# Loops over pairs of sequences in a one-core transformer block, written out for every engine

## The chip, the cores and the metric

One core of a Trainium2 chip runs one program for five engines: TensorE (PE, with PEld for its weight loads), VectorE (DVE), ScalarE (ACT), GpSimd (POOL) and SyncE (SP, which here only issues DMAs). The metric is the device time of one execution in microseconds, as the median of three runs.

## What is computed

The reference normalises 32 sequences of 256 tokens with 128 channels, and adds to the input a windowed attention of 16 heads and a feed-forward block with one expert of 16 for each token, beside a shared one:

```python
xn = _layernorm(x, axis=-1)
# attention: heads of 8 channels, a query sees its last 32 keys
scores = jnp.einsum('bhqd,bhkd->bhqk', Q, K) / scale
scores = jnp.where(allowed[None, None], scores, -jnp.inf)
attn = jax.nn.softmax(scores, axis=-1)
out = jnp.einsum('bhqk,bhkd->bhqd', attn, V)
...
# feed-forward: top-1 router, silu-gated experts, and a shared gated block
gate_up = jnp.einsum('eth,ehf->etf', masked_inputs, gate_up_proj)
expert_out = jnp.einsum('etf,efh->eth', up * jax.nn.silu(gate), down_proj)
shared = jax.nn.silu(x @ w_gate.T) * (x @ w_up.T) @ w_down.T
x = x + attention(xn) + shared + expert_out.sum(axis=0)
```

## The kernel before

The work has three stages. The first, up to about 88 us, loads `x`, normalises it, transposes it and computes the router's logits. The second is attention with the shared feed-forward block. The third, from about 586 us, takes the tokens that were sorted by expert in 80 tiles and scatters the results onto the output.

The change concerns the second stage. It handles 32 sequences (a "batch" in the code, `n` from 0 to 31) in 16 pairs (`i` from 0 to 15). A batch has 16 steps `j`. In a step PE makes the second scores of two heads (L790), ACT takes their exponential into `probs` (L640), and PE multiplies these by the values two steps later (`add_values`, L811). In between, by fixed tables of steps, stands all other work: the first scores of the batch after next (L777) with their maxima on DVE (L1117), the projections of q and k (L750), of v (L756), the shared block's gate and up (L763), the turn of the attention's result (L822, L829), the sum that goes back to the residual (L838, L841), and the transposition of the maxima (L851, once in a batch, at step 10). The order on each engine is written by hand and every dependence is a semaphore that counts up.

SP brings in for each pair the transposed input (L386) and, for each batch, six DMAs of 128 KB (L398) that copy `parts`, three bf16 pieces of q and three of k, into one of four `stack` buffers. ACT may overwrite `parts` for the pair after next only when those copies have landed (`take_qk`, L607).

The pairs are run by `over_pairs` on PE, ACT, DVE and SP. Pairs 0 and 1 are written out, pairs 2 to 13 are a hardware loop of six turns with two pairs (four batches) in the body, and pairs 14 and 15 are written out again. The engine's own loop register gives the turn, so every semaphore target in the body is a register: `Step.wait` (L139) adds the turn's share to the target by a register instruction ahead of the waiting one. `Count.enter` and `leave` do the same for DVE's own chain. `pass_wait` is a semaphore increment that stands between two waits on SP and PE. POOL has no such loop. It is written out, before and after.

The two lines at the loop's head and the register sum behind each wait are these:

```python
with eng.Fori(0, 6) as turn:
    for i in (2, 3):
        emit(i, Step(turn * 2))
```

The branch at the end of the body belongs to the loop's line, L346, in the profile.

Of the kernel before, what the change touches and what calls it, by code (L numbers as in the profile page):

```python
# [123 lines left out]
SHARED_PER_PAIR = 16  # L124


class Step:


    def __init__(self, ahead=None):  # L130
        self.ahead = ahead

    def value(self, at_ref, per_pair):
        return at_ref if self.ahead is None else at_ref + self.ahead * per_pair

    def wait(self, eng, sem, at_ref, per_pair):

        if self.ahead is not None or at_ref > 0:
            eng.wait_ge(sem, self.value(at_ref, per_pair))  # L139


class Count:


    def __init__(self, eng, sem):
        self.eng, self.sem, self.n, self.extra = eng, sem, 0, None

    def link(self, ins):

        ins.then_inc(self.sem, 1)  # L150
        self.n += 1
        self.eng.wait_ge(self.sem, self.n if self.extra is None else self.extra + self.n)
# [8 lines left out]

    def enter(self, turn, per_turn):
        self.extra, self.start, self.per_turn = turn * per_turn, self.n, per_turn

    def leave(self, turns):
        assert self.n - self.start == self.per_turn, (self.n - self.start, self.per_turn)
        self.n, self.extra = self.start + turns * self.per_turn, None


def build(nc, x, wq, bq, wk, bk, wv, bv, wo, bo, wr, wgu, wdn, wg, wu, wd, cst, mask_q, mask_k, tok, out):  # L170
    ctx = ExitStack()
    with ctx:
# [107 lines left out]
        prepared, waits_passed = sem("prepared"), sem("waits_passed")  # L280
# [34 lines left out]
        def wait_last(eng, sems, uses, step):  # L315

            last = {}
            for use in uses:
                if use in SHARED:
                    b = SHARED[use] % 2  # L320
                    last[b] = max(last.get(b, 0), SHARED[use] // 2 + 1)
            for b, at in last.items():
                step.wait(eng, sems[b], at, SHARED_PER_PAIR // 2)

# [17 lines left out]
        def over_pairs(eng, emit, count=None, per_turn=0):  # L342

            for i in (0, 1):
                emit(i, Step())
            with eng.Fori(0, 6) as turn:  # L346
                if count:
                    count.enter(turn, per_turn)
                for i in (2, 3):
                    emit(i, Step(turn * 2))  # L350
            if count:
                count.leave(6)
            for i in (14, 15):
                emit(i, Step())
# [5 lines left out]

        def pass_wait(eng):

            eng.sem_inc(waits_passed, 1)
# [7 lines left out]
        def _(sp):  # L371
# [8 lines left out]
            def load_xnT(i, step):  # L380

                if i >= 2:
                    shared_wait_out(sp, [("up", i - 2, 1)], step)
                    pass_wait(sp)
                src = xnT_dram[i] if step.ahead is None else xnT_dram[bass.ds(step.ahead + i, 1), :, :].rearrange("a p n -> (a p) n")
                sp.dma_start(xnT[i % 2][:, :], src).then_inc(xnT_loaded[i % 2], 16)  # L386

            def stack_parts(n, step):

                i, half = n // 2, (n % 2) * SEQ  # L390
                step.wait(sp, parts_made, 2 * i + 2, 2)
                pass_wait(sp)
                if n >= SLOTS:
                    step.wait(sp, second_out, ITEMS * (n - SLOTS + 1), 2 * ITEMS)
                    pass_wait(sp)
                for row, q_part, k_part in zip(PART_ROWS, Q_PARTS, K_PARTS):
                    both = parts_of(n // 2 if step.ahead is None else 1)[:, q_part:3 + k_part + 1:3 + k_part - q_part, half:half + SEQ]
# [7 lines left out]
            def store_rest(i, step):  # L405

                step.wait(sp, bo_added, i + 1, 1)
                if step.ahead is None:
                    sp.dma_start(out_by_chunk[i], x_res[:, i * PT:i * PT + PT, :]).then_inc(out_stored, 16)
                else:  # L410
                    pass_wait(sp)
                    sp.dma_start(out_by_chunk[bass.ds(step.ahead + i, 1), :, :, :].rearrange("a p k d -> (a p) k d"),
                                 x_res[:, bass.ds(step.ahead * PT + i * PT, PT), :]).then_inc(out_stored, 16)

            plain = Step()
# [26 lines left out]
            over_pairs(sp, pair)  # L442
# [21 lines left out]
        def _(pool):  # L464
# [23 lines left out]
            plain = Step()  # L488
# [70 lines left out]
        def _(act):  # L559
# [21 lines left out]
            def take_xnT(c):  # L581
# [4 lines left out]
                if c in (2, 3):  # L586
                    wait_last(act, shared_out, [("q", c - 2, 0), ("k", c - 2, 0)], Step())
# [9 lines left out]
            def take_qk(what, i, step):  # L597

                b = shared_wait_out(act, [(what, i, 0)], step)
                if what == "q":  # L600

                    step.wait(act, parts_made, 2 * i, 2)
                    if i >= 2:
                        for n in (2 * i - 2, 2 * i - 1):
                            step.wait(act, stack_loaded[n % SLOTS], 96 * (n // SLOTS + 1), 48)
                full, part, scale, bias = (q32, 0, DH**-0.5, bqs) if what == "q" else (k32, 3, 1.0, bk_sb)
                act.activation(parts_of(i if step.ahead is None else 1)[:, part, :], shared_bank[b][:, :], ACT.Identity, bias=bias[:, :], scale=scale)  # L607
                act.activation(full[:, :], shared_bank[b][:, :], ACT.Identity, bias=bias[:, :], scale=scale).then_inc(shared_used[b], 1)  # L608

            def take_max(n, step):  # L610
                b = shared_wait_out(act, [("max", n, 0)], step)

                step.wait(act, max_loaded, 16 * n, 32)
                act.activation(maxT[:, :], shared_bank[b][0:3 * HEADS, 0:SEQ // 2].bitcast(BF16), ACT.Copy).then_inc(shared_used[b], 1)

            def take_att(n, step):

                step.wait(act, att_added, QUADS * (n + 1), 2 * QUADS)
# [15 lines left out]
            def batch(n, i, step):  # L634
                for j in range(ITEMS):

                    width = K_ITEM[item(j)[1]][2]
                    step.wait(act, second_out, ITEMS * n + j + 1, 2 * ITEMS)
                    step.wait(act, att_added, QUADS * n + j // 2 - 1, 2 * QUADS)
# [23 lines left out]
            plain = Step()  # L663
# [23 lines left out]
            over_pairs(act, pair)  # L687
# [33 lines left out]
        def _(pe):  # L721
# [20 lines left out]
            def project_first(what, i):  # L742
                b = shared_open(pe, (what, i, 0), Step())
# [3 lines left out]
            def project(what, i, step):  # L747
                b = shared_open(pe, (what, i, 0), step)
                step.wait(pe, xnT_loaded[i % 2], 16 * (i // 2 + 1), 8)
# [16 lines left out]
            def first_scores(n, unit, step):  # L766
                side, half = divmod(unit, 2)
                if unit == 0:
                    step.wait(pe, stack_loaded[n % SLOTS], 96 * (n // SLOTS + 1), 48)

                step.wait(pe, max_taken, UNITS * n + unit - 1, 2 * UNITS)
# [529 lines left out]
```

## Time and profile before

| | us |
|---|---|
| median of 3 runs | 747.2 |
| lowest, highest | 745.56, 748.89 |
| the profiled execution, whole | 750.24 |
| its span, first to last instruction | 748.4 |
| PE busy in it | 624.5 |
| PEld, DVE, ACT, POOL busy | 410.1, 395.9, 388.8, 311.4 |

The profile is of one execution. Its whole time is 3.0 us over the median. Busy times of engines overlap, so they don't add up to the span. "Issue" as what ended an idle time means that the engine waited for no semaphore that the profile shows.

### The profile page before, as it was taken

The page shows a single profiled execution, that of the slowest core. Times are in us where ns is not written, and L with a number is a line of the kernel's source. Part 1 is how long each engine was busy: PE and PEld are TensorE (multiplying, and loading weights), DVE is VectorE, ACT ScalarE, POOL GpSimd, SP SyncE. Part 2 cuts the span into 40 slices and gives each one's busy share as a digit, 9 for nine tenths or more (in the row PEclk, how much of TensorE's full clock was granted, in tenths as well). Part 3 has the DMA queues.
Part 4 walks back from the last instruction along what each step waited for, and adds up shares of the span by engine and source line. Part 5 has one row for each costly group of instructions (what it writes and reads, how often), then busy time and mean ns, then how long its engine had stood idle before and what let it go on. Part 6 is the DMA issues. An engine that isn't in the chain of part 4 may idle for free.

```text
span 748.4 us, 24847 instructions
## 1 busy us (share of the span) xinstructions
PE 624.5 (83%) x9044; PEld 410.1 (55%) x9044; DVE 395.9 (53%) x1000; ACT 388.8 (52%) x1042; POOL 311.4 (42%) x351
## 2 busy tenths in 40 slices
PE   3768869889769996995997799699999899999970
PEld 2657526556446655563664566455755566665540
DVE  4671667966436552662645366355641366665540
ACT  3665244556436563663654466366557355555530
POOL 4653000148704241450523123043030388888885
PEclk9855679999889998997999899899999899999995
DMA  9553288255552643545264243433513155555530
GB/s 257 170 127 114 57 185 191 50 108 110 151 108 66 120 119 60 135 107 107 73 128 111 44 101 72 93 67 75 102 41 74 20 72 73 71 67 70 70 38 0
DMA packets 113457, 71.23 MB, mean 95 GB/s; under 512 B 9728, under 2 KB 106624, under 8 KB 113344
## 3 DMA queue, kind: packets, MB, share of 16 engines
q1 hardware_dynamic: 82512, 43.69, 27.9%
q0 software_dynamic: 15696, 15.10, 12.0%
q10 hardware_dynamic: 15136, 10.78, 5.5%
q8 instruction: 89, 1.46, 0.8%
q14 instruction: 24, 0.20, 0.1%
HBM read 21.26 MB, written 23.36 MB: 60 GB/s over the span
## 4 chain that ended last, share of the span: by engine, by line
PE 48%; issue 9%; DMA 9%; DVE 5%; POOL 3%; ACT 2%; SPq 2%; POOLq 0%; ACTq 0%; DVEq 0%
PE bank L811 8%; PE bank L790 8%; PE bank L763 7%; PE bank L959 6%; DMA stack<-parts 4%; DMA out<-stack 4%; PE bank L841 3%; PE bank L777 3%; PE bank L948 3%; POOL out L550 3%; SPq L398 2%; PE bank L838 2%; PE bank L756 2%; PE bank L941 1%; DVE neg_max L1117 1%
## 5 line engine op out<-in xcount | busy, mean ns | idle before, releaser
L640 ACT ACTIVATE probs<-bank 128x320 f32<-128x320 f32 (+1 forms) x512 | 194.6, 411 | 180.2 <-PE bank L790 175.1
L790 PE MATMUL bank<-stack 123*128 123x160 bf16 (+1 forms) x1024 | 137.0, 234 | 49.8 <-issue 32.4
L520 POOL TENSOR_TENSOR x_res<-x_res,bo_sb 128x512 f32<-128x512 f32 x16 | 21.3, 1329 | 327.4 <-DVE x_res L1148 327.4
L790 PEld LDWEIGHTS bank<-stack 123*128 123x128 bf16 x1024 | 78.5, 100 | 144.0 <-issue 80.5
L1117 DVE TENSOR_REDUCE neg_max<-bank 128x8 f32<-128x512 f32 x128 | 87.6, 688 | 109.8 <-PE bank L777 106.6
L550 POOL DMA_INDIRECT out<-stack x80 | 124.5, 1556 | 27.1 <-issue 17.1
L811 PE MATMUL bank<-probs,v_sb 128*18 128x160 f32 (+1 forms) x2048 | 116.9, 300 | 3.6 <-issue 3.5
L959 PE MATMUL bank<-gu_sb,stack 128*128 x160 | 82.8, 600 | 0.2 <-ACT stack L696 0.2
L512 POOL DMA_INDIRECT sorted_keep<-send,slot x64 | 67.1, 1049 | 27.5 <-issue 14.6
L777 PE MATMUL bank<-stack 120*32 120x64 bf16 x4096 | 62.6, 201 | 1.9 <-issue 1.1
L777 PEld LDWEIGHTS bank<-stack 120*32 120x32 bf16 x4096 | 59.5, 101 | 6.7 <-issue 1.6
L704 ACT ACTIVATE stack<-bank 128x256 f32<-128x256 f32 x80 | 30.7, 384 | 48.0 <-PE bank L959 48.0
L811 PEld LDWEIGHTS bank<-probs,v_sb 128*18 128x18 f32 x2048 | 35.0, 97 | 35.9 <-issue 7.3
L1227 DVE SCALAR_TENSOR_TENSOR stack<-stack,bank 128x256 f32<-128x256 f32 x80 | 33.4, 418 | 32.4 <-ACT stack L704 32.3
L948 PE MATMUL bank<-dn_sb,stack 128*128 x320 | 50.1, 279 | 0.1
L941 PEld LDWEIGHTS bank<-cst_sb,stack 128*128 128x128 f32 x160 | 18.2, 140 | 53.2 <-DVE stack L1230 52.2
L1003 DVE TENSOR_TENSOR q<-q,parts 128x512 f32<-128x512 f32 x15 | 10.4, 696 | 64.5 <-ACT q L608 64.5
L1155 DVE SCALAR_TENSOR_TENSOR gated<-th,bank 128x512 f32<-128x512 f32 x32 | 21.8, 682 | 40.3 <-ACT th L632 36.5
L948 PEld LDWEIGHTS bank<-dn_sb,stack 128*128 128x128 f32 x320 | 41.8, 190 | 0.6 <-issue 0.3
L841 PE MATMUL bank<-wd_sb,hT 128*128 128x128 f32 x256 | 39.9, 280 | 0.0
L763 PE MATMUL bank<-xnT,wg_sb 128*128 128x512 f32 x64 | 38.1, 680 | 1.4 <-DVE x_res L1148 1.4
L763 PE MATMUL bank<-xnT,wu_sb 128*128 128x512 f32 x64 | 38.1, 678 | 0.0
(131 smaller groups left out, 1005.9 us busy)
## 6 DMA issues: line engine op xcount, KB each, us to landing
stack<-parts SPq DMA_DIRECT2D x180, 128.0 KB
sorted_keep<-blank ACTq DMA_DIRECT2D x10, 528.0 KB, 8.2
stack<-sorted_keep SPq DMA_DIRECT2D x80, 66.0 KB, 2.0
x_res<-in_x SPq DMA_DIRECT2D x16, 256.0 KB, 5.0
xnT_keep<-dn_sb ACTq DMA_DIRECT2D x16, 256.0 KB, 3.3
xnT<-xnT_keep SPq DMA_DIRECT2D x16, 256.0 KB
gu_sb<-in_wgu POOLq DMA_DIRECT2D x16, 256.0 KB
out<-x_res SPq DMA_DIRECT2D x15, 256.0 KB, 6.2
```

Of the source, the lines that this page charges most:

```text
L512: nc.gpsimd.indirect_dma_start(sorted_dram, bass.IndirectOffsetOnAxis(slot[:, t:t + 1].bitcast(U32), 0), send[:, b, k, :], None, bounds_ch ...
L550: nc.gpsimd.indirect_dma_start(out, bass.IndirectOffsetOnAxis(ring[:, s % RING, D:D + 1].bitcast(U32), 0), e_y[:, s % 8, :], None, bounds_ ...
L640: act.activation(probs[:, j % 4, :, 0:width], second_bank[j % 2][:, :].rearrange("p (u w) -> p u w", u=2)[:, :, 0:width], ACT.Exp).then_in ...
L763: nc.tensor.matmul(shared_bank[b][:, :], w[:, f * P:(f + 1) * P], xnT[i % 2][:, :], start=True, stop=True).then_inc(shared_out[b], 1)
L777: last = nc.tensor.matmul(first_bank[unit % 2][blk * WINDOW:(blk + 1) * WINDOW, k * BAND:(k + 1) * BAND], stack[n % SLOTS][0:ROWS_Q, h, 0, ...
L790: last = nc.tensor.matmul(second_bank[j % 2][:, u * 256:u * 256 + width], stack[n % SLOTS][0:ROWS_K, h, 1, k0:k0 + P], stack[n % SLOTS][0: ...
L811: last = nc.tensor.matmul(att_bank[n % 2][row:row + 2 * (DH + 1), col:col + width], values[:, place * (DH + 1):(place + 2) * (DH + 1)], pr ...
L841: last = nc.tensor.matmul(into, hT[:, i % 2, f, at:at + P], wd_sb[:, f * D:(f + 1) * D], start=False, stop=(f == 1))
L948: last = nc.tensor.matmul(shared_bank[s % 2][:, 0:D], e_hT[:, s % 2, f * P:(f + 1) * P], dn_sb[:, bass.ds(experts[s] * (2 * D) + f * D, D) ...
L959: nc.tensor.matmul(first_bank[s % 2][:, :], rowT[:, s % 2, :], gu_sb[:, bass.ds(experts[s] * (2 * F), 2 * F)], start=True, stop=True).then ...
L1117: nc.vector.tensor_reduce(neg_max[:, n % 2, side, GROUPS * half:GROUPS * (half + 1)], first_bank[unit % 2][:, :].rearrange("p (h w) -> p h ...
L1227: nc.vector.scalar_tensor_tensor(e_gated[:, s % 2, :], e_th[:, s % 2, :], 1.0, first_bank[s % 2][:, 0:F], ALU.add, ALU.mult).then_inc(e_ga ...
```

## The change

All 16 pairs are written out on PE, ACT, DVE and SP. All targets of waits are constants, so the register sums, the branch, `Count.enter`, `Count.leave` and `pass_wait` are gone, and the DMAs of L386 and L412 have fixed addresses. What each engine computes, and in which order, stays. Its core:

```diff
-    def wait(self, eng, sem, at_ref, per_pair):
-
-        if self.ahead is not None or at_ref > 0:
-            eng.wait_ge(sem, self.value(at_ref, per_pair))
+    def wait(self, eng, sem, at):
+
+        if at > 0:
+            eng.wait_ge(sem, at)
...
-        def over_pairs(eng, emit, count=None, per_turn=0):
-
-            for i in (0, 1):
-                emit(i, Step())
-            with eng.Fori(0, 6) as turn:
-                if count:
-                    count.enter(turn, per_turn)
-                for i in (2, 3):
-                    emit(i, Step(turn * 2))
-            if count:
-                count.leave(6)
-            for i in (14, 15):
-                emit(i, Step())
+        def over_pairs(emit):
+
+            for i in range(PAIRS):
+                emit(i, plain)
...
-        def pass_wait(eng):
-
-            eng.sem_inc(waits_passed, 1)
...
                 if i >= 2:
                     shared_wait_out(sp, [("up", i - 2, 1)], step)
-                    pass_wait(sp)
-                src = xnT_dram[i] if step.ahead is None else xnT_dram[bass.ds(step.ahead + i, 1), :, :].rearrange("a p n -> (a p) n")
+                src = xnT_dram[i]
                 sp.dma_start(xnT[i % 2][:, :], src).then_inc(xnT_loaded[i % 2], 16)
```

In the built programs PE has 8,764 instructions before, 2,146 of them in the loop's body (a matmul of fp32 counted as the four that the trace shows, one of bf16 as two), and 18,990 after. Written the same way, what PE executes is 19,496 before. ACT goes from 1,239 to 2,014 instructions, DVE from 999 to 1,407, SP from 257 to 393. POOL stays at 524.

On PE, before, the body ends with the last step of an odd batch and the branch. These are the last rows of the body and then its first, which the branch goes back to (`stack` is one of the four buffers, `bank` a PSUM bank):

```order
L763 MATMUL bank<-xnT,wu_sb 128x512
L139 REGISTER_ALU
L790 MATMUL bank<-stack 128x128 x2
L139 REGISTER_ALU
L790 MATMUL bank<-stack 128x128 x2
L811 MATMUL bank<-probs,v_sb 18x160 x4
L346 REGISTER_ALU
L346 COMPARE_AND_BRANCH
```

```order
L346 ISA
L139 REGISTER_ALU
L790 MATMUL bank<-stack 128x160 x2
L139 REGISTER_ALU
L790 MATMUL bank<-stack 128x160 x2
L811 MATMUL bank<-probs,v_sb 18x128 x4
L139 ISA x2
L777 MATMUL bank<-stack 32x64 x32
```

The same place on PE in the changed kernel, from the end of batch 7 into batch 8 (L728 is the old L763, L755 the old L790, L776 the old L811, L742 the old L777):

```order
L728 MATMUL bank<-xnT,wu_sb 128x512
L755 MATMUL bank<-stack 128x128 x4
L776 MATMUL bank<-probs,v_sb 18x160 x4
L755 MATMUL bank<-stack 128x160 x4
L776 MATMUL bank<-probs,v_sb 18x128 x4
L742 MATMUL bank<-stack 32x64 x32
```

The branch and the register instructions are gone, and the matmuls stand in the same order.

On ACT, the end of the body and then its head before:

```order
L139 REGISTER_ALU
L640 ACTIVATE probs<-bank 128x320
L139 REGISTER_ALU x2
L640 ACTIVATE probs<-bank 128x2x128 x2
L346 REGISTER_ALU
L346 COMPARE_AND_BRANCH
```

```order
L346 ISA
L139 ISA
L640 ACTIVATE probs<-bank 128x320
L139 REGISTER_ALU
L640 ACTIVATE probs<-bank 128x320
```

The same place on ACT now (L606 is the old L640, L586 the old L620):

```order
L606 ACTIVATE probs<-bank 128x320 x2
L606 ACTIVATE probs<-bank 128x2x128 x2
L606 ACTIVATE probs<-bank 128x320 x2
L586 ACTIVATE att<-bank 128x512
```

Here too only the loop's own instructions are gone.

## Rows read from the trace of the kernel before

**Rows 1.** Waits, whole span: engine line waited for: us in total, times, longest us.

```profile
ACT probs L640 <- PE bank L790: 175.1, 223, 8.1
...
PE bank L790 <- issue: 32.4, 5, 7.8
...
ACT parts L607 <- DMA stack<-parts: 15.0, 6, 5.7
```

**Rows 2.** The loop's line L346: durations ns min/median/max, first and last start.

```profile
L346 PEldq COMPARE_BRANCH  x6: 79/3348/3387, 216.3 to 534.1; - x6
...
L346 DVEq COMPARE_BRANCH  x6: 50/56/67, 216.7 to 534.5; - x6
...
L346 ACTq COMPARE_BRANCH  x6: 40/45/58, 216.9 to 534.7; - x6
```

**Rows 3.** The same line from 534.0 to 534.5 us, the last turn's end.

```profile
L346 PEldq COMPARE_BRANCH  x1: 79/79/79, 534.1 to 534.1; - x1
```

**Rows 4.** Timeline 216 to 224 us: start us, us, engine line op tiles [idle before].

```profile
216.62 0.47 PE L811 MATMUL bank<-probs,v_sb 128*18 128x160 f32 x8
...
219.91 0.10 PEld L790 LDWEIGHTS bank<-stack 123*128 123x128 bf16 x1 [3.15 <-issue]
223.09 0.69 PE L790 MATMUL bank<-stack 123*128 123x160 bf16 x4 [6.00 <-issue]
```

**Rows 5.** DMA queues, first from 217.1 to 219.9 us, then from 219.95 to 223.1.

```profile
q8 instruction: 1, 0.02, 2.0%
```

```profile
q8 instruction: 1, 0.02, 2.1%
```

**Rows 6.** The page, part 3: packets, MB and share of the instruction queues.

```profile
q8 instruction: 89, 1.46, 0.8%
q14 instruction: 24, 0.20, 0.1%
```

**Rows 7.** Windows behind the first gap: busy time by engine, PEclk, DMA share, GB/s.

```profile
223.10:226.60 3.50, 3.50 (x60) 2.73 (x63) 1.18 (x3) 1.78 (x5) 0.00 (x0) 0.50 0.62 100
226.60:230.00 3.40, 3.40 (x112) 2.96 (x108) 2.47 (x6) 1.48 (x5) 0.00 (x0) 1.00 0.04 7
```

**Rows 8.** Timeline of PE: step 0 and step 10 (L851) of batches 8, 20, 10.

```profile
232.67 0.29 PE L851 MATMUL bank<-ident_bf,max_parts 128*48 128x128 bf16 x2
```

```profile
415.45 0.69 PE L790 MATMUL bank<-stack 123*128 123x160 bf16 x4 [6.37 <-issue]
...
425.99 0.29 PE L851 MATMUL bank<-ident_bf,max_parts 128*48 128x128 bf16 x2
```

```profile
251.58 0.59 PE L790 MATMUL bank<-stack 123*128 123x160 bf16 x4
...
259.82 0.29 PE L851 MATMUL bank<-ident_bf,max_parts 128*48 128x128 bf16 x2
```

**Rows 9.** Timeline of PE: L829 to L851, batch 27 in the loop, 29 written out.

```profile
527.24 0.41 PE L829 MATMUL bank<-cst_sb,att_n 128*128 128x128 f32 x2 [0.37 <-DVE att_n L1139]
530.68 0.29 PE L851 MATMUL bank<-ident_bf,max_parts 128*48 128x128 bf16 x2
```

```profile
553.29 0.41 PE L829 MATMUL bank<-cst_sb,att_n 128*128 128x128 f32 x2 [0.17 <-DVE att_n L1139]
556.74 0.29 PE L851 MATMUL bank<-ident_bf,max_parts 128*48 128x128 bf16 x2
```

**Rows 10.** Timeline of ACT: q taken in batches 6, 20 and 26.

```profile
199.13 0.69 ACT L607 ACTIVATE parts<-bank,bqs 128x512 bf16<-128x512 f32 x1 [5.04 <-DMA stack<-parts]
```

```profile
428.29 0.69 ACT L607 ACTIVATE parts<-bank,bqs 128x512 bf16<-128x512 f32 x1 [0.60 <-PE bank L750]
```

```profile
518.88 0.69 ACT L607 ACTIVATE parts<-bank,bqs 128x512 bf16<-128x512 f32 x1 [1.30 <-DMA stack<-parts]
```

**Rows 11.** Timeline of PE: gaps inside batch 10 (in the loop) and 28 (written out).

```profile
261.87 0.46 PE L811 MATMUL bank<-probs,v_sb 128*18 128x160 f32 x7 [1.29 <-issue]
```

```profile
544.32 0.41 PE L811 MATMUL bank<-probs,v_sb 128*18 128x128 f32 x8 [1.57 <-issue]
```

More of the change, by code:

```diff
@@ L322, in wait_last @@
             for b, at in last.items():
-                step.wait(eng, sems[b], at, SHARED_PER_PAIR // 2)
+                step.wait(eng, sems[b], at)
         def shared_wait_out(eng, uses, step):
@@ L405, in store_rest @@
             def store_rest(i, step):
[L407 to L415, printed above, removed]
+                step.wait(sp, bo_added, i + 1)
+                sp.dma_start(out_by_chunk[i], x_res[:, i * PT:i * PT + PT, :]).then_inc(out_stored, 16)
             for i in (0, 1):
@@ L685, in pair @@
                 batch(2 * i + 1, i, step)
-            over_pairs(act, pair)
+            over_pairs(pair)
             take_att(BATCHES - 1, plain)
@@ L748, in project @@
                 b = shared_open(pe, (what, i, 0), step)
-                step.wait(pe, xnT_loaded[i % 2], 16 * (i // 2 + 1), 8)
+                step.wait(pe, xnT_loaded[i % 2], 16 * (i // 2 + 1))
                 nc.tensor.matmul(shared_bank[b][:, :], (wq_sb if what == "q" else wk_sb)[:, :], xnT[i % 2][:, :],
@@ L768, in first_scores @@
                 if unit == 0:
[L769 to L771 removed]
+                    step.wait(pe, stack_loaded[n % SLOTS], 96 * (n // SLOTS + 1))
+                step.wait(pe, max_taken, UNITS * n + unit - 1)
                 for k in range(GROUPS):
@@ L785, in second_scores @@
                 if j == 0:
-                    step.wait(pe, max_loaded, 16 * (n + 1), 32)
-                step.wait(pe, exp_done, ITEMS * n + j - 1, 2 * ITEMS)
+                    step.wait(pe, max_loaded, 16 * (n + 1))
+                step.wait(pe, exp_done, ITEMS * n + j - 1)
                 for u in range(2):
@@ L798, in add_values @@
                 (_, q0, width), i = K_ITEM[side], n // 2
-                step.wait(pe, exp_done, ITEMS * n + 2 * quad + 2, 2 * ITEMS)
+                step.wait(pe, exp_done, ITEMS * n + 2 * quad + 2)
                 if quad == 0:
@@ L802, in add_values @@
                         shared_wait_used(pe, [("v", i, 0), ("v", i, 1)], step)
-                    step.wait(pe, att_taken, n - 1, 2)
+                    step.wait(pe, att_taken, n - 1)
                 for u in range(4):
@@ L818, in turn @@
                 b = shared_open(pe, ("turn", n, 0), step)
-                step.wait(pe, att_taken, n + 1, 2)
+                step.wait(pe, att_taken, n + 1)
                 for qt in range(2):
@@ L845, in turn_max @@
             def turn_max(n, step):
-                step.wait(pe, max_split, n + 1, 2)
+                step.wait(pe, max_split, n + 1)
                 b = shared_open(pe, ("max", n, 0), step)
-                pass_wait(pe)
                 view = shared_bank[b][:, :].bitcast(BF16)
@@ L994, in take_stats @@
                 last.then_inc(moments_done, 1)
-            plain = Step()
             def split(i, step):
-                parts = parts_of(i if step.ahead is None else 1)
+                parts = parts_of(i)
                 for k, full in enumerate((q32, k32)):
@@ L1121, in split_max @@
             def split_max(n, step):
-                step.wait(dve, max_taken, UNITS * (n + 1), 2 * UNITS)
+                step.wait(dve, max_taken, UNITS * (n + 1))
                 wait_last(dve, shared_out, [("max", n - 1, 0)], step)
@@ L1137, in normalise @@
                 nc.vector.reciprocal(recip[:, :, :], heads[:, :, :, DH]).then_inc(recip_done, 1)
-                step.wait(dve, recip_done, n + 1, 2)
+                step.wait(dve, recip_done, n + 1)
                 nc.vector.tensor_tensor(att_n[:, :, :].rearrange("p q (g s d) -> p (q g) s d", s=2, d=DH), heads[:, :, :, 0:DH],
@@ L1151, in take_gate @@
                 b = shared_wait_out(dve, [("gate", i, f)], step)
-                step.wait(dve, tanh_done, 2 * i + f + 1, 2)
+                step.wait(dve, tanh_done, 2 * i + f + 1)
                 shared_wait_used(dve, [("up", i + f - 1, 1 - f)], step)
@@ L1217, in pair @@
                 batch(2 * i + 1, i, step)
-            over_pairs(dve, pair, own, 2 * (2 * 3 + 4))
+            over_pairs(pair)
             normalise(BATCHES - 1, plain)
```

58 lines of the change are left out of this document (22 added, 36 removed).

## The prediction

> **What bounds the kernel now.** I read the waits first. ACT, DVE and POOL wait mostly for PE, ACT alone 175.1 us for the second scores [rows 1], so in attention PE sets the pace, and what counts is the time in which PE does nothing. One line stands out there: PE idles before L790 five times, 32.4 us in all and up to 7.8 us at once, and no semaphore ends it [rows 1]. The loop has six turns, so its branch goes back five times.
>
> The loop's own line settles where this is. PE's compare-and-branch takes 3348 ns in the median and 79 ns in one case [rows 2], and that one is the last turn's, where the program falls through [rows 3]. On ACT and DVE the same branch takes 40 to 67 ns whether it goes back or not [rows 2]. The timeline around the first return shows what follows. PE's last group of matmuls starts at 216.62 and takes 0.47. Then one weight load is issued at 219.91, and the next matmul at 223.09, 6.00 us after the last one ended [rows 4]. So there are two stops, one of about 2.8 us at the branch and one of about 3.1 us a few instructions into the body. In each of the two stretches exactly one packet of the queue for instructions moves [rows 5]. I read this as two blocks of code, fetched one after the other: the block that holds the body's head, and, once PE reaches its end, the next. The 89 packets of q8 carry 1.46 MB, 16.4 KB each [rows 6]. PE executes 19,496 instructions, and its body of 2,146 is far longer than what one such packet can hold, while ACT's and DVE's bodies are 255 and 142 instructions and their branches find their code in place.
>
> The Trainium skill says of this (Runtime: NRT & Kernel Launch, Instruction fetch mechanics) that code comes in blocks of 16 KiB, 256 instructions, of which PE holds 2048, and that a taken branch whose target isn't held waits for a fetch. By that rule the body of 2,146 just misses being held. The trace agrees as to the wait, with its 3348 ns. How much PE holds, no row here shows.
>
> **The change part by part.** All of it is counted against the profiled execution, 750.24 us.
>
> *The five returns.* They go, with their two stops each: 32.4 us [rows 1]. Nothing takes their place on PE. The instruction that follows the branch is a second-scores matmul whose inputs are there, since the same step in the middle of the body, batch 10's at 251.58, has no gap before it [rows 8]. In straight code the next block comes in while the current one runs: of the 89 packets [rows 6] only ten fall to the stops, and hardly any of the others shows up as a gap.
>
> *The clock behind them.* After each stop PE's granted clock is 0.50 for a while. It is 0.50 from 223.1 to 226.6 although PE is busy all the time, and 1.00 again after [rows 7], which is 1.2 and then 2.4 GHz. To price this I take a distance that is the same work in every even batch, from the first matmul of step 0 to L851. Batch 10, which follows no stop, takes 259.82 - 251.58 = 8.24 us [rows 8]. Batch 8, behind the first stop, takes 232.67 - 223.09 = 9.58 us [rows 4, 8], and batch 20 takes 425.99 - 415.45 = 10.54 us [rows 8]. These are the smallest and the largest of the five, 1.34 and 2.30 over. The middle of the two, 1.8, times five is 9.1 us. It goes with the stops, since no other long gap of PE lies between 216 and 578 us.
>
> *The register sums.* 92 of them stand in PE's body, and more on ACT and DVE. One might hope for time from these. I compare the same stretch, L829 to L851, in the loop and written out: 530.68 - 527.24 = 3.44 us in batch 27, and 556.74 - 553.29 = 3.45 us in batch 29 [rows 9]. They hide behind matmuls and exponentials that are under way. I count nothing, with bounds of 1 us either way. `pass_wait` is an increment between two waits, and the fixed addresses spare SP a few register instructions in a turn of 63 us; I put both into the same bounds.
>
> *What the stops covered.* While PE stood still, SP went on copying `parts` for the next batches. Now PE and ACT arrive six microseconds earlier at the step where ACT may overwrite `parts`. In batch 20, behind a stop, ACT waits there for PE alone [rows 10]. In batch 26, without one, it waits 1.30 us and for the copies [rows 10], some 0.7 more. The five like batch 26 wait between 0.6 and 1.3, and batch 6, the first of the kind, stands apart with 5.04 us [rows 10]. So behind each of the five places where the stop goes I expect a wait 0 to 0.7 longer, 0.4 each, and 5 x 0.4 = 2.0 us are given back. For the range I keep 0 and one case like batch 6.
>
> *Code for the straight stream.* A fetch can be late in straight code too. Batch 10 has a gap of 1.29 us that no semaphore explains, batch 28 one of 1.57 us outside the loop [rows 11], and two more of this kind stand between batch 4 and batch 31. Both shown fall into a stretch in which the copies of `parts` are running. The changed program brings in about as many blocks, so there are about as many chances. I count nothing, and 4 us either way for the range, three more or three fewer such gaps.
>
> ACT, DVE and SP now stream code that they held before, 2,014 instead of 1,239 instructions on ACT, 1,407 instead of 999 on DVE, 393 instead of 257 on SP. The second instruction queue moved 24 packets, 0.20 MB [rows 6], which I take as theirs and POOL's, since these four programs of 3,019 instructions in all fit it (some 126 instructions each). The changed ones have 4,338, so about 34 packets, ten more. In the written-out batches on both sides of the loop these engines stream too, and the stretch of rows 9 doesn't suffer. Cost nothing.
>
> *The sum.* 32.4 + 9.1 - 2.0 = 39.5 us. 750.24 - 39.5 = 710.7 for a profiled execution. Before stood 3.0 over its median, so the median should be 747.2 - 39.5 = 707.7, rounded to **708 us**. The third stage starts when PE is through with attention and has its own pace, so it shifts as a whole.
>
> **The rivals.**
>
> *The copies of `parts` take the stops' place.* Every pair moves the same bytes in less time. If all five places turned into batch 6's, each would cost 5.04 us in place of 0.60 and one clock dip of 1.8, so 6.2, together 31 against the 2 counted: 747.2 - 41.5 + 31 = 737. With one or two of them it is 712 to 718. For it speaks batch 6, against it the five later batches in the middle of a turn, which wait at most 1.30 [rows 10]. Chance 0.12, most of it for one or two.
>
> *The straight stream stumbles more often.* If a late fetch of 1.3 us came once in each of 24 batches, 31 us would be lost, and 737 results too. Against it stands that four such gaps are all there is in 28 batches. Chance 0.05.
>
> *Slower: code that was held must now come in for ACT, DVE and SP.* Their ten additional packets could each stop the pipeline as PE's second stop does, for 3.1 us, with the clock dip of 1.8 behind it, 4.9 each. All ten would cost 49 us, and 747.2 - 41.5 + 49 = 755. From nine exposed fetches on, this eats all that is won. It needs prefetch to fail on these engines, and the batches written out before show no such stop. Chance 0.02.
>
> *It doesn't do what it should.* The gap could belong to the place, the end of four batches, and not to the branch: then the time stays at 747. Against it stands the last turn's end, with the same work around it and 79 ns [rows 3]. Chance 0.03. The Trainium skill has a rule that leads to the same end (Advanced Engine Details and Errata, Control Flow Timing): a compare-and-branch takes about 108 ns. By that, five would give 0.5 us and leave the time at 747. The trace agrees for the branches that fall through or find their code, 79 and 45 ns, and not for the five at 3.3 us, and the rows decide.
>
> **How the numbers follow.** Forecast 0.78, copies 0.12, late code 0.05, slower 0.02, no effect 0.03. The range takes the forecast's bounds: on the low side 41.5 + 4 + 1 = 46.5, so 700.7, and about 2 more for the spread of runs, 699. On the high side the copies' rival with two cases, 718, plus 4 for late code, 722. I give **699 to 722**. A measurement of this kernel can tell about 0.5% from no change. Faster by more than that: 0.78 + 0.12 + 0.05 = 0.95. Within it 0.03, slower 0.02.
>
> **What would show it.** In the changed profile the wait of PE for "issue" before the second scores (now L755) should fall from 32.4 us to a few, none over 2. The packets of q8 should fall from 89 by two to three for each return, and those of q14 rise from 24 to about 34. (By the 256 instructions a block that the Trainium skill's same section gives, 18,990 make 74.) PEclk in the windows of attention behind batch 7 should be 1.00. ACT's wait for the copies at `parts` should grow from 15.0 us to about 17. PE's busy time should fall by some 5 to 9 us, by the clock alone. I am wrong if long gaps of PE remain at batches 8, 12, 16, 20 and 24, or if ACT waits for the copies for 5 us there.

## The result, and the profile after

| | before | after |
|---|---|---|
| median, us | 746.99 (4 runs, 745.56 to 748.89) | 705.72 (4 runs, 704.47 to 708.95) |
| the profiled execution, whole | 750.24 | 705.01 |
| its span | 748.4 | 703.2 |
| PE busy in it | 624.5 | 611.5 |

The ratio is 0.9453, with a 95% interval of 0.9413 to 0.9492. The medians lie 41.3 us apart, the two profiled spans 45.2 us, since the profiled execution of before stood 3.3 us above its median and that of after 0.7 below.

The waits of the changed kernel (engine, line, what it waited for: us in total, times, longest us). They answer to [rows 1]; L755 is the old L790, L606 the old L640, L573 the old L607:

```profile
ACT probs L606 <- PE bank L755: 123.5, 195, 2.0
...
PEld bank L755 <- issue: 53.8, 185, 0.7
...
ACT parts L573 <- DMA stack<-parts: 19.5, 9, 7.1
...
PE bank L755 <- ACT probs L606: 13.7, 10, 6.3
```

The line of 32.4 us in which PE waited for "issue" is gone. ACT's wait for the second scores shrank by 51.6 us, from 175.1 to 123.5: much of that wait had been PE's stops, passed on. The weight loads' "issue", 53.8 us, is many short waits, none over 0.7 us. ACT's wait for the copies of `parts` grew by 4.5 us.

The page's queues for instructions, which answer to [rows 6]:

```profile
q8 instruction: 74, 1.21, 0.7%
q14 instruction: 34, 0.28, 0.1%
```

18,990 instructions of PE in 74 packets are some 257 in each. In the loop the same work took 15 packets more. By that size some two of them carry its 506 additional instructions, and 13 are left for the five returns, two to three each.

Windows of both kernels (start and end in us, then their length, busy time of PE, PEld, DVE, ACT and POOL, the granted clock, the DMA share and GB/s): attention from its first second-score matmul to its last, and the rest. First before:

```profile
88.10:578.80 490.70, 422.39 (x7819) 272.48 (x7820) 265.77 (x585) 266.07 (x690) 148.29 (x191) 0.94 0.47 101
578.80:748.40 169.60, 142.49 (x755) 89.48 (x754) 85.25 (x243) 78.02 (x244) 126.58 (x82) 0.92 0.41 53
```

and after:

```profile
88.90:535.40 446.50, 414.83 (x7815) 265.34 (x7813) 264.60 (x585) 265.17 (x690) 147.23 (x191) 0.97 0.51 111
535.40:703.20 167.80, 138.27 (x756) 88.14 (x754) 85.69 (x243) 77.29 (x244) 126.53 (x82) 0.94 0.40 54
```

Attention is 44.2 us shorter. PE's busy time in it fell by 422.39 - 414.83 = 7.6 us, and its idle time by (490.70 - 422.39) - (446.50 - 414.83) = 68.3 - 31.7 = 36.6 us. Of these 36.6, the five stops are 32.4, and 4.2 remain. The rest of the program is 1.8 us shorter, and attention starts 0.8 us later: 44.2 + 1.8 - 0.8 = 45.2.

The same place as in [rows 4], the end of batch 7 and the head of batch 8, in the timeline of PE (start us, us, engine, line, operation and tiles):

```profile
214.93 0.47 PE L776 MATMUL bank<-probs,v_sb 128*18 128x160 f32 x8
215.45 0.50 PE L755 MATMUL bank<-stack 123*128 123x160 bf16 x4
215.88 0.41 PE L776 MATMUL bank<-probs,v_sb 128*18 128x128 f32 x8
...
223.60 0.29 PE L815 MATMUL bank<-ident_bf,max_parts 128*48 128x128 bf16 x2
```

There is no gap, and the four matmuls of step 0 take 0.50 us where they took 0.69 behind the stop. From there to L815 batch 8 takes 223.60 - 215.45 = 8.15 us, against 9.58 before. The same in batch 20:

```profile
386.10 0.50 PE L755 MATMUL bank<-stack 123*128 123x160 bf16 x4
...
394.24 0.29 PE L815 MATMUL bank<-ident_bf,max_parts 128*48 128x128 bf16 x2
```

That is 8.14 us, against 10.54. The clock gave back 1.4 and 2.4 us in the two batches from which it was priced. Over all five batches behind a stop the distance was 50.35 us in sum and is 40.7 now.

One place got worse. At batch 6 ACT may not yet overwrite `parts`, and PE then stands still until ACT goes on, 6.33 us for 4.73 before. The rows are ACT's and PE's timeline there; the first answers to the 5.04 us of [rows 10]:

```profile
198.01 0.69 ACT L573 ACTIVATE parts<-bank,bqs 128x512 bf16<-128x512 f32 x1 [7.11 <-DMA stack<-parts]
```

```profile
199.66 0.40 PE L755 MATMUL bank<-stack 123*128 123x128 bf16 x2 [6.33 <-ACT probs L606]
```

The next one, at batch 8, is 2.40 us on ACT and 2.01 on PE:

```profile
227.63 0.69 ACT L573 ACTIVATE parts<-bank,bqs 128x512 bf16<-128x512 f32 x1 [2.40 <-DMA stack<-parts]
```

```profile
229.27 0.29 PE L755 MATMUL bank<-stack 123*128 123x128 bf16 x2 [2.01 <-ACT probs L606]
```

### The profile page after: what moved, and what is told of

Same layout as the page of the kernel before. It is cut to its first block, busy times and chain, and to the rows that moved or that the text cites. A ratio compares the mean times of both kernels' runs of the same rounds, so it can differ in the third digit from the quotient of the medians.

```text
span 703.2 us, 23325 instructions
## 1 busy us (share of the span) xinstructions
PE 611.5 (87%) x9044; PEld 400.4 (57%) x9044; DVE 395.0 (56%) x1000; ACT 387.2 (55%) x1042; POOL 310.5 (44%) x351
## 4 chain that ended last, share of the span: by engine, by line
PE 49%; DMA 10%; issue 7%; POOL 5%; DVE 3%; SPq 3%; ACT 2%; POOLq 0%; DVEq 0%; ACTq 0%
PE bank L776 9%; PE bank L755 8%; PE bank L728 7%; PE bank L922 6%; DMA out<-stack 5%; DMA stack<-parts 5%; PE bank L742 4%; PE bank L911 3%; PE bank L806 3%; POOL out L516 2%; SPq L371 2%; PE bank L803 2%; PE bank L904 2%; PE bank L721 1%; POOL sorted_keep L478 1%
## 5 line engine op out<-in xcount | busy, mean ns | idle before, releaser
L606 ACT ACTIVATE probs<-bank 128x320 f32<-128x320 f32 (+1 forms) x512 | 194.9, 412 | 131.4 <-PE bank L755 123.5
L755 PE MATMUL bank<-stack 123*128 123x160 bf16 (+1 forms) x1024 | 134.1, 230 | 15.7 <-ACT probs L606 13.7
L755 PEld LDWEIGHTS bank<-stack 123*128 123x128 bf16 x1024 | 76.0, 98 | 112.0 <-issue 53.8
L776 PE MATMUL bank<-probs,v_sb 128*18 128x160 f32 (+1 forms) x2048 | 114.2, 295 | 0.1
L742 PE MATMUL bank<-stack 120*32 120x64 bf16 x4096 | 62.2, 197 | 2.9 <-issue 1.4
L742 PEld LDWEIGHTS bank<-stack 120*32 120x32 bf16 x4096 | 58.0, 98 | 7.1 <-issue 1.9
L776 PEld LDWEIGHTS bank<-probs,v_sb 128*18 128x18 f32 x2048 | 34.5, 96 | 31.1 <-issue 1.4
L904 PEld LDWEIGHTS bank<-cst_sb,stack 128*128 128x128 f32 x160 | 18.9, 140 | 53.8 <-DVE stack L1192 51.4
L728 PE MATMUL bank<-xnT,wg_sb 128*128 128x512 f32 x64 | 38.4, 684 | 1.5 <-DVE x_res L1110 1.4
L728 PE MATMUL bank<-xnT,wu_sb 128*128 128x512 f32 x64 | 37.5, 668 | 0.0
```

Of the source, the lines that this page charges most:

```text
L606: act.activation(probs[:, j % 4, :, 0:width], second_bank[j % 2][:, :].rearrange("p (u w) -> p u w", u=2)[:, :, 0:width], ACT.Exp).then_in ...
L728: nc.tensor.matmul(shared_bank[b][:, :], w[:, f * P:(f + 1) * P], xnT[i % 2][:, :], start=True, stop=True).then_inc(shared_out[b], 1)
L742: last = nc.tensor.matmul(first_bank[unit % 2][blk * WINDOW:(blk + 1) * WINDOW, k * BAND:(k + 1) * BAND], stack[n % SLOTS][0:ROWS_Q, h, 0, ...
L755: last = nc.tensor.matmul(second_bank[j % 2][:, u * 256:u * 256 + width], stack[n % SLOTS][0:ROWS_K, h, 1, k0:k0 + P], stack[n % SLOTS][0: ...
L776: last = nc.tensor.matmul(att_bank[n % 2][row:row + 2 * (DH + 1), col:col + width], values[:, place * (DH + 1):(place + 2) * (DH + 1)], pr ...
```

## The experiments

Each change is made to the kernel before, unless it says otherwise. The ratios are against runs of the kernel before on the same chip, whose medians were 749.0 to 749.7 us.

### PE alone, and all but PE

Which engine's loop costs the time? In the first kernel PE alone is written out, so that its waits compare with constants (`pass_wait` stays); in the second ACT, DVE and SP are, and PE keeps its loop.

```diff
-        def over_pairs(eng, emit, count=None, per_turn=0):
+        def over_pairs(eng, emit, count=None, per_turn=0, written_out=False):
+            if written_out:
+                for i in range(PAIRS):
+                    emit(i, Step())
+                return
...
-            over_pairs(pe, pair)
+            over_pairs(pe, pair, written_out=True)
```

> PE alone is written out over all 16 pairs, with constants; ACT, DVE and SP keep their loops, their register waits and branches. Theory (PE's five returns to code that it doesn't hold): all of the gain, 705 to 709 us, PE's wait for issue before the second scores a few us instead of 32.4, q8 at about 74 packets and q14 at about 24. Rival (register waits and branches on ACT, DVE and SP cost part of it): 715 to 740. Rival (it needs all four engines): 747.

Measured: 706.89 us, ratio 0.942 (0.9373 to 0.9467), 74 packets of q8 and 24 of q14. No wait of PE for issue is listed at the second scores. ACT's wait for the copies is there as in the changed kernel:

```profile
ACT probs L644 <- PE bank L794: 127.4, 223, 1.8
...
ACT parts L611 <- DMA stack<-parts: 23.9, 13, 6.7
```

The other way round:

> The other half: ACT, DVE and SP are written out, PE keeps its loop. Theory: no gain, 745 to 749 us, PE's compare-and-branch again at 3.3 us five times, q8 at 89 packets, q14 at about 34. Rival (registers on the other engines matter): 715 to 740.

Measured: 748.39 us, ratio 0.9983 (0.9944 to 1.0022), 89 packets of q8, 34 of q14. PE's branch takes 3912 ns in the median, and the waits keep the stops:

```profile
PEld bank L794 <- issue: 86.9, 187, 6.7
PE bank L794 <- issue: 36.6, 6, 10.5
```

So PE alone carries the whole gain, and what ACT, DVE and SP stream in addition, ten packets of q14, costs nothing that can be measured. This settles the rival that was slower than before.

### Is it register sums or the branch?

PE written out, but the waits of pairs 2 to 13 still go through a register that holds zero, loaded once, with the register sums of the loop before them.

```diff
+            if written_out:
+                got = [eng.value_load(expert_of[0:1, SORTED:SORTED + 1], min_val=0, max_val=1)]
+                for i in range(PAIRS):
+                    emit(i, Step(got[0] * 2) if 2 <= i < 14 else Step())
+                return
```

> As e1, PE written out, but its waits in pairs 2 to 13 compare with registers again, with a register sum ahead of nearly each (the register is zero, loaded once), some 520 sums and no branch. Theory (sums hide behind matmuls): within 2 us of e1, 705 to 710. Rival (the sums or register waits are part of the gain): 3 to 15 us over e1.

Measured: 711.85 us, ratio 0.9499 (0.9449 to 0.9549). That is some 5 us over the kernel with constants and outside the 2 us that were expected. The sums themselves show no cost: in batches without a gap PE needs 12.54 us from the transposition of the maxima in an odd batch to the next one in this kernel and 12.55 in the one with constants. What differs are three gaps of PE of 1.55, 1.63 and 1.40 us, which end at 253, 367 and 421 us, and that no semaphore explains. The first:

```profile
253.20 0.27 PE L782 MATMUL bank<-stack 120*32 120x64 bf16 x11 [1.55 <-issue]
```

Together they are 4.6 us, and attention takes 452.4 us here and 447.8 in the profiled execution of the kernel with constants. Over their whole spans these two executions lie only 1.7 us apart, as that with the sums was the fastest of its kernel and the other the slowest, so the 5 us between the medians are not laid to the gaps one for one. They are of the kind of [rows 11], a block of code that comes late: in each of the three the last packet of q8 before it took 1.40 to 1.43 us, and the gap ends 1.5 to 1.6 us after that packet has landed, as the second stop of [rows 4] ends 1.5 us after its packet. That the additional instructions shift the block limits, and so which blocks come late, is my reading; the runs with padding below bear on it.

### The second stop: three instructions more

I had read the second stop as the next block, fetched once PE reaches the end of the one with the body's head. That head would then lie a few instructions before a block's end. Three instructions at the start of PE's program push it over the limit:

```diff
+            for _ in range(3):
+                pe.sem_inc(waits_passed, 1)
             pe.wait_ge(const_loaded, 32)
```

> The kernel before, with three semaphore increments added at the very start of PE's program, where PE waits for its constants. From the trace of before, the second stop of each return lies three instructions behind the loop's head, so three more instructions ahead put the head at a block's start. Theory (two blocks fetched one after the other): the first stop of 2.8 us stays, the second of 3.1 to 4.9 us goes, five times, with half or more of the clock dip behind it: 16 to 23 us gained, 724 to 731. Rival (the stop belongs to the branch or to the place as a whole): 747, two stops as before. Rival (the clock dip needs only one stop): 731.

Measured: 731.76 us, ratio 0.9762 (0.9713 to 0.9811), 84 packets of q8, one less for each return. Three instructions are *added*, and the kernel is some 18 us faster. Its waits:

```profile
PEld bank L792 <- issue: 62.3, 161, 4.2
...
PE bank L792 <- issue: 16.0, 5, 3.8
```

The branch's line (durations min/median/max) and the head of batch 8:

```profile
L346 PEldq COMPARE_BRANCH  x6: 79/3565/4356, 219.2 to 518.9; - x6
```

```profile
222.86 0.71 PE L792 MATMUL bank<-stack 123*128 123x160 bf16 x4 [2.85 <-issue]
```

The branch still waits for its block, 3565 ns. The second stop is gone, and PE's idle time behind a return is 2.85 us instead of 6.00. The two stops are two blocks, as predicted, and the second depends on where the head lies in its block. The clock's dip didn't go with it. The distance of [rows 8] sums to 49.4 us over the five batches behind a return, against 50.35 with two stops and 41.2 for five like batch 10. So one stop of 2.9 to 3.8 us costs nearly the whole dip, and the time lies at the rival that said so, 731, and just above the range of the theory.

### How much code does PE hold?

The prediction left this open beside a rule by which a body of 2,146 just misses. I shortened the body by leaving out first-score matmuls in the loop: 24, 16 or 8 of the 32 in each group (a batch has four groups). That gives bodies of 1,378, 1,634 and 1,890 instructions. These kernels leave out work that the result needs, so their times are compared among themselves; ACT's exponentials are scaled down so that nothing overflows. The edit, for 24:

```diff
-                                   ACT.Exp).then_inc(exp_done, 1)
+                                   ACT.Exp, scale=2.0**-10 if n >= 4 else 1.0).then_inc(exp_done, 1)
...
+                        if step.ahead is not None and 4 * k + blk < 24:
+                            continue
```

> How long may PE's loop be? The kernel before, with 24 of the 32 first-score matmuls of each unit left out in the loop's body, so that the body has 1,378 instructions instead of 2,146 (ACT's exponentials of the batches from 4 on are scaled by 2^-10 so that nothing overflows; the output of these batches isn't the reference's). Theory (PE keeps a stretch of past code, as ACT does whose 255 instructions cost 45 ns at the branch): all six branches below 150 ns, no stops, time equal to e7_out_short within 4 us. Rival (every taken branch on PE fetches, whatever the length): 3.3 us five times, 20 to 40 us over e7_out_short.

Measured: 707.88 us (two runs, 712.16 and 703.59), ratio 0.9445 (0.9361 to 0.953), 31 packets of q8.

```profile
L346 PEldq COMPARE_BRANCH  x6: 83/215/239, 217.7 to 498.1; - x6
```

The branch goes back in 215 ns, over the 150 that were expected and far below 3348. The body is held: no stop, and only 31 packets of code for the whole program.

> The same with 8 of 32 matmuls left out: 1,890 instructions in the body, below the 2,048 that the Trainium skill gives for PE (Runtime: NRT & Kernel Launch, Instruction fetch mechanics), but over more than seven blocks. If all 2,048 are usable for a loop: branches below 150 ns. If the block that is fetched ahead takes the place of the oldest, or blocks cut by the body's ends count whole: 3.3 us five times as before. I lean to the second, 0.6.

Measured: 741.64 us, ratio 0.9896 (0.9841 to 0.9951), 83 packets.

```profile
L346 PEldq COMPARE_BRANCH  x6: 79/3633/4364, 213.9 to 528.2; - x6
```

```profile
PE bank L792 <- issue: 33.7, 6, 8.5
```

This body isn't held, although 1,890 is under 2,048. So far the limit could be a number of instructions between 1,378 and 1,890, or the number of blocks that a body lies across. A body of 1,634 is 6.4 blocks of 256 instructions, and lies across seven or eight of them, as it begins in its block. So I ran it twice, as it is and with three instructions ahead, which take it from eight blocks to seven.

> As e5_body1378, with 16 of 32 first-score matmuls left out of each unit in the loop: a body of 1,634 instructions. The head lies three instructions before the end of a block, so with blocks of 256 the body touches eight blocks (3 + 6.4 blocks), where 1,378 touched seven and was held, and 1,890 touched nine and wasn't. Theory (eight blocks of room, of which one is taken by the block fetched ahead, so at most seven may be touched): not held, PE's branch 3.3 us or more five times, over 30 us of stops, q8 near 80 packets. Rival (eight touched still fit): branch below 250 ns, about 700 to 710 us.

Measured: 743.18 us (8 runs), ratio 0.9938 (0.9898 to 0.9978), 77 packets.

```profile
L346 PEldq COMPARE_BRANCH  x6: 79/3590/3870, 217.0 to 533.6; - x6
```

```profile
224.32 0.69 PE L792 MATMUL bank<-stack 123*128 123x160 bf16 x4 [6.54 <-issue]
```

> The same body of 1,634 with three increments more at the start of PE's program, so that the head is at a block's start and the body touches seven blocks. Theory: held, branch below 250 ns, no stops, q8 near 35 packets, and some 35 us faster than e11_body1634. Rival (what counts is the length alone): the same as e11_body1634, less the second stop at most.

Measured: 707.48 us (2 runs), ratio 0.9426 (0.9394 to 0.9458), 32 packets.

```profile
L346 PEldq COMPARE_BRANCH  x6: 76/210/243, 219.5 to 494.3; - x6
```

The same work and the same number of instructions in the body, and three semaphore increments ahead of the loop take 35.7 us off. The branch falls from 3590 to 210 ns, and in the held loop q8 moves no packet at all between 219 and 498 us. Without the increments it moves 77 - 32 = 45 more, nine for each return: the eight blocks of the body, and one beyond it, were fetched anew in each turn. On these bodies seven blocks were held and eight weren't.

The Trainium skill says that PE's memory for code holds 2048 instructions, refilled in blocks of 256, as a FIFO (Runtime: NRT & Kernel Launch, Instruction fetch mechanics). Those are eight blocks. The runs agree if one of them is taken by the block that is fetched ahead, which is my reading and not something that a row shows. The same section of the Trainium skill has a taken branch wait for a fetch when its target lies outside a current window of two pages. With the wait the runs agree, at 3.3 to 3.6 us; with the two pages they don't, as a body across seven blocks went back in 215 ns, and the measurement decides.

### The shortened work, written out

To price what the held loop of 1,378 still costs, the same matmuls are left out of the changed kernel.

```diff
+                        if 6 <= n < 30 and 4 * k + blk < 24:
+                            continue
```

> The same shortened work as e5_body1378 (24 of 32 first-score matmuls left out in the same batches, same scaling), written out: the reference point for it. PE's work falls by up to 24 x 4 x 0.34 us = 33 us, of which ACT's pace will hide a part: 675 to 695 us.

Measured: 700.65 us (2 runs), ratio 0.9349 (0.9293 to 0.9404), above the 675 to 695 that were expected. The held loop's 707.88 is 7 us more, where up to 4 were expected. Waits of this kernel, then of the held loop:

```profile
ACT parts L573 <- DMA stack<-parts: 34.9, 13, 6.9
```

```profile
ACT parts L607 <- DMA stack<-parts: 40.2, 13, 8.9
```

5.3 us stand there, of 12.7 between these two executions, as the profile of the held loop is of the slower of its two runs. These lie 8.6 us apart, and the two intervals overlap, so whether a held loop costs anything against straight code stays open. The other reading is firmer. With three quarters of the first scores left out of 24 batches, the time falls by 5 us only, while ACT's wait for the copies grows from 19.5 to 34.9 us and PE's wait for `probs` from 13.7 to 28.7. With less to do, PE waits in the end for SP's copies of `parts`, which I take for the reason why the forecast of 675 to 695 failed.

### Taking that next limit away

`parts` gets a second buffer, so that ACT may overwrite one while the other is still copied. The room is the down weights' tile of experts 10 to 15, whose load moves behind attention. This is made to the changed kernel.

```diff
+        parts_odd = dn_sb[:, 5 * PAIR:8 * PAIR].bitcast(BF16).rearrange("p (a n) -> p a n", a=6)
...
-            return parts_first if i == 0 else parts
+            return parts_first if i == 0 else parts_odd if i % 2 else parts
...
-                    if i >= 2:
-                        for n in (2 * i - 2, 2 * i - 1):
+                    if i >= 3:
+                        for n in (2 * i - 4, 2 * i - 3):
```

> On top of the changed kernel, parts gets a second buffer (in the place of the down-projection weights of experts 10 to 15, which are loaded after pair 15's copies), so that ACT needn't wait for the copies of the pair before. In the changed kernel this wait is 19.5 us in 9 times, up to 7.1. Theory (what the stops no longer cover is this wait): it goes, and PE gains its idle time at batches 6, 8, 10, 14 (6.3 + 2.0 + 1.2 + 1.1 us) and part of a clock dip: 694 to 699 us. Rival (the copies are late themselves, so PE waits for stack in their place): 702 to 706.

Measured: 696.59 us, ratio 0.929 (0.925 to 0.9331), whose interval lies below that of the changed kernel. ACT's wait for the copies is off the list, and a smaller one, of the first scores on PE and PEld, stands in its place:

```profile
PEld bank L752 <- DMA stack<-parts: 8.2, 2, 5.2
PE bank L752 <- DMA stack<-parts: 7.7, 2, 5.0
```

```profile
128.00 0.62 PE L752 MATMUL bank<-stack 120*32 120x64 bf16 x32 [4.95 <-DMA stack<-parts]
```

From its step 0 to that of the next, batch 6 takes 12.54 us instead of 19.53, and batch 2, where that row stands, 23.03 instead of 16.70. The limit is now the copies themselves, early in attention. This is the fastest version of all runs: about 9 us under the changed kernel by the medians, 12 by the ratios.

### Shifting the blocks of the changed kernel

If late blocks depend on where the limits lie, padding the straight code by half a block should move the stage by some us. 128, then 200 semaphore increments stand at the start of PE's program in the changed kernel, where I took PE to be waiting for data anyway, so that they would be hidden.

```diff
+            for _ in range(128):
+                pe.sem_inc(passed, 1)
```

> The changed kernel with 128 semaphore increments at the very start of PE's program, where PE waits for its constants: all of PE's code moves by half a block of 256. It tells how much of the result is luck of where blocks end. Theory (a fetch is late in straight code only when it meets the copies of parts in a stretch that PE passes quickly, as the e4_registers run showed with three gaps of 1.4 to 1.6 us that e1_pe_out hasn't): zero to four gaps of 1.0 to 1.7 us before the second scores or values, 704 to 711 us. Rival (where blocks end doesn't matter, the increments are hidden): equal to the changed kernel within 1 us.

Measured: 712.2 us, ratio 0.9498 (0.9465 to 0.9531).

```profile
PE bank L697 <- issue: 20.5, 1, 20.5
```

> The same with 200 increments, a third position of the blocks. Theory: again 704 to 711 us, in step with the count of its own late fetches, each 1.0 to 1.7 us. Rival: within 1 us of the changed kernel.

Measured: 721.97 us, ratio 0.965 (0.9609 to 0.969).

```profile
PE bank L697 <- issue: 31.7, 1, 31.7
```

The increments weren't hidden: PE's first matmul waits for them. 72 more cost 31.7 - 20.5 = 11.2 us, 0.16 us each, and both times lie above the 704 to 711 us that were expected. So the times of these two say nothing on the question, and only the stage does. From its first to its last second-score matmul it takes 446.5 us in the changed kernel, 450.4 with 128 and 446.0 with 200. With 128 there is one late block in it, 1.58 us at 98.55 us; with 200 there is none. So the stage differs by up to some 4 us, of which the late block explains 1.6 at most. Each figure is of one execution, and the runs of the changed kernel alone differ by 4.5 us (704.47 to 708.95), so it isn't shown that the shift moved the stage, nor where the rest comes from.

## Why the prediction came out as it did

Forecast were 708 us, with 699 to 722; measured are 705.7. The sum of 39.5 us stands against 41.3 by the medians and 45.2 in the two profiled executions. Step by step:

- **Five returns, 32.4 us.** Held. The wait is gone, nothing took its place, and PE alone carries the gain (0.942 with PE alone written out, 0.9983 with all but PE). That the two stops are two blocks was shown by three instructions that take the second away. The packets came as forecast, 89 to 74 and 24 to 34.
- **The clock, 9.1 us.** Held in size. The five distances behind the stops shrank by 50.35 - 40.7 = 9.6 us in sum. PE's busy time in attention fell by 7.6 only, as some dips remain or are new: behind the 2.01 us wait at batch 8 the granted clock is 0.50 from 230.4 to 233.8 us, where the prediction had 1.00 throughout. Over the whole program the busy time fell by 13.0, outside the 5 to 9 that I had named. Of the other 5.4, 1.2 lie before attention and 4.2 in the last stretch, whose granted clock is 0.94 for 0.92: before, PE ran at half the clock at the step from attention to the experts, and after it does not. The sum of the prediction had that stretch shift as a whole; it became 1.8 us shorter. I don't count this as the change's doing. The loop on PE with the rest written out (748.39 us) has no such dip there and 138.3 us of PE busy in that stretch, and the straight code with 128 increments has one, and 142.5 us. The window of before, then that of after:

```profile
581.60:588.40 6.80, 5.43 (x18) 3.97 (x19) 0.84 (x2) 0.88 (x3) 1.27 (x1) 0.50 0.00 0
```

```profile
538.00:545.00 7.00, 4.88 (x25) 3.09 (x26) 2.40 (x7) 1.88 (x7) 1.26 (x1) 1.00 0.00 0
```

- **Register sums, 0.** Held as to the sums, by the 12.54 and 12.55 us of equal stretches. The kernel that keeps them is slower by 5 us all the same. Three late blocks account for the 4.6 us that its attention is longer, and the rest isn't traced.
- **What the stops covered, 2.0 us given back.** The mechanism was right and its place wrong. ACT's wait for the copies grew by 4.5 us (15.0 to 19.5, for the 17 forecast), but not by 0.4 at each of the five places: batch 6, which stood ahead of every stop, went from 5.04 to 7.11 and batch 8 from 0.60 to 2.40, while batches 12 and 20, behind a stop before, still wait for PE alone. All waits of ACT at the five places behind a stop went from 3.0 to 4.8 us. PE paid less for it than ACT. Its own wait for `probs` went from 16.2 to 13.7 us, since two early ones got shorter, in batch 0 from 4.56 to 1.65 and in batch 4 from 1.60 to 0.20, and with them PE came to batch 6 earlier.
- **Late blocks, 0, with 4 us either way.** Inside its bounds, but not 0. The four gaps of before (0.7, 1.3, 0.7 and 1.6 us, 4.2 in all) are gone. In the changed kernel PE waits for issue 2.4 us in attention, in seven short pieces of at most 0.41 us. So this brought some 2 us of the 4.2 by which PE's idle time fell beyond the 32.4; the shorter wait for `probs` brought 2.5, and small ones cancel. I take it for chance more than a gain of the change, since the other kernels with straight code had none, one or four gaps of 0.9 us and more.
- **Streaming on ACT, DVE and SP, 0.** Held, by the run with all but PE written out.

Of the rivals, the copies in the stops' place came true in a small part, at batches 6 and 8. The other three didn't come true: there was no late block in every batch, no stop through the code of ACT, DVE and SP, and the time moved. The Trainium skill gives a compare-and-branch some 108 ns (Advanced Engine Details and Errata, Control Flow Timing). The 79 and 45 ns that the prediction set beside it lie below that, the returns whose body was held at twice that, 210 ns, and the others far from it, at 3.3 to 3.6 us. It was right to let the branch's row decide. That 2,146 "just misses" being held was too kind to the loop: 1,890 isn't held either, and 1,634 only in one of two positions.

## What to carry to other kernels

Look at the row of a loop's branch first, engine by engine: on these kernels some tens to 240 ns meant that its body is held, and 3 us and more that each turn pays for the fetch, a possible second stop behind it and the clock's dip. Here that was 8 us for each of five returns, on PE alone. Count the blocks of 256 instructions that PE's body lies across, with four instructions for a matmul of fp32 and two for one of bf16; up to seven were held here. Beyond that write the body out, or shorten or shift it. And ask what the stops had covered: here it was the copies out of one buffer, worth another 9 us with a second one.

## What the runs showed of the hardware that I had not expected

- Three semaphore increments ahead of a loop took 18 us off one kernel (second stop gone) and 35.7 us off another (body held).
- One stop of 2.9 to 3.8 us brought nearly the same dip of the granted clock as two in a row, 5.8 to 7.8 us together: 49.4 against 50.35 us over five equal distances.
- A body of 1,634 instructions was held or not by its position alone, at 210 against 3590 ns for the branch.
- When a body isn't held, none of it is kept: nine packets went for each return of the 1,634 instructions, which are 6.4 blocks.
- Semaphore increments in a row on PE cost 0.16 us each, by the kernels with 128 and with 200.
- Straight code had no late block of 1.4 us and more in the changed kernel and with 200 increments, one with 128, and three with register sums, in one execution each. Behind the three, q8's packet had taken 1.40 to 1.43 us, against 0.9 us for the shortest.
